# Filling the rows of ones under two bf16 key stacks by DMA instead of by GpSimd memsets

## The diff under test

Each core gets one more input, `ones_rows`, of 3 x 4096 float32 words, each of which holds two bf16 ones. SyncE issues one DMA for each stack, after the copies of q; the one of the second stack waits until the last matmuls of the scan are done, since the buffer shares its memory with theirs. The eight memsets and their waits on GpSimd are gone, and TensorE waits on one semaphore for each stack.

```diff
+            def ones_below(s):
+
+                if s:
+                    sp.wait_ge(y_full, NT)
+                sp.dma_start(g.kst[s][KROWS:KROWS + MROWS, :, :].rearrange("r h t -> r (h t)"),
+                             g.ones_rows.bitcast(BF16)).then_inc(stack_ones[s], 16)
...
                 stack_q(s)
+                ones_below(s)
                 if s:
                     store_max(0)
                 stack_k(s, 0)
...
                 pool.wait_ge(ysq_ready, c + 1)
-                if s:
-                    pool.wait_ge(stack_ones, cc + 1)
                 nc.gpsimd.tensor_tensor(g.ysq2[:, :, :], ...)
...
-                    if s:
-                        heads = slice(HG * cc, HG * (cc + 1))
-                        pool.wait_ge(xs_ready, NXC * SPANS)
-                        pool.wait_ge(cdec_ready, c)
-                        pool.wait_ge(hsq_ready, (NJ - 1) * SPANS)
-                        pool.wait_ge(hacc_ready, NJ * SPANS - 1)
-                        pool.wait_ge(yacc_ready, c)
-                        pool.wait_ge(hss_rstd, s + (1 if cc >= 2 else 0))
-                        pool.memset(g.kst[0][KROWS:KROWS + MROWS, heads, :], 1.0).then_inc(stack_ones, 1)
...
-            pool.wait_ge(stack_ones, TT)
             filled(pool, ("proj", SPANS - 1, TT - 1))
             pool.memset(g.vext[:, :, :, AD:VW], 0.0).then_inc(v_const, 1)
...
             last_root(1)
             last_root(2)
-            pool.wait_ge(y_full, NT)
-            for f in range(TT):
-                if f == 0:
-                    pool.wait_ge(ln_rstd, 2 + len(LAST_TILES))
-                pool.memset(g.kst[1][KROWS:KROWS + MROWS, HG * f:HG * (f + 1), :], 1.0).then_inc(stack_ones, 1)
-            pool.wait_ge(stack_ones, 2 * TT)
             third_part(3)
...
-                pe.wait_ge(stack_ones, TT * (1 + T))
+                pe.wait_ge(stack_ones[0], 16)
+                if T:
+                    pe.wait_ge(stack_ones[1], 16)
```

More of the change, by code:

```diff
@@ L196, in build @@
 def build(nc, u, W_in, conv_w, conv_b, dt_bias, A_log, D_param, norm_w, W_out0, w_gate_up, w_proj,
-          W_qkv, b_qk, b_v, W_out1, b_out1, w_ffn, b_ffn, gamma, beta, own, unseen1, unseen2, out):
+          W_qkv, b_qk, b_v, W_out1, b_out1, w_ffn, b_ffn, gamma, beta, own, unseen1, unseen2, ones_rows, out):
     with ExitStack() as ctx:
@@ L628, in one_sequence @@
     xqT_ready, xgf_ready, xghi_ready, xglo_ready = sem("xqT_ready"), sem("xgf_ready"), sem("xghi_ready"), sem("xglo_ready")
-    stack_ones = sem("stack_ones")
+    stack_ones = [sem(f"stack_ones{s}") for s in range(SPANS)]
     q_loaded = [sem(f"q_loaded{s}") for s in range(SPANS)]
@@ L2063 @@
         args[name] = nc.dram_tensor(f"in_{name}", shape, _mybir.dt.from_np(a.dtype), kind="ExternalInput").ap()
-    for name, shape in (("own", (P, QB)), ("unseen1", (P, SPAN)), ("unseen2", (P, QB))):
+    for name, shape in (("own", (P, QB)), ("unseen1", (P, SPAN)), ("unseen2", (P, QB)), ("ones_rows", (MROWS, AH * SPAN // 2))):
         args[name] = nc.dram_tensor(f"in_{name}", shape, F32, kind="ExternalInput").ap()
@@ L2072, in places @@
         key = _np.arange(SPAN)
-        return {"in_own": (key[:P, None] == token[None, :QB]).astype(_np.float32),
+        return {"in_ones_rows": _np.full((MROWS, AH * SPAN // 2), 0x3F803F80, _np.uint32).view(_np.float32),
+                "in_own": (key[:P, None] == token[None, :QB]).astype(_np.float32),
                 "in_unseen1": _np.where(key[None, :] <= token[:, None], 0.0, NEG).astype(_np.float32),
```

## What the kernel has to compute

```python
xn = _layernorm(x)
x = x + mamba_block(xn, ...) + ternary_swiglu(xn, ...)        # layer 0: chunked state-space scan, D_INNER = 512
xn = _layernorm(x)
x = x + causal_attention(xn, W_qkv, b_qkv, W_out, b_out) + ternary_linear(xn, ...)   # layer 1

# causal attention of layer 1: 16 heads of 16
scores = einsum('bqhe,bkhe->bhqk', q, k) / sqrt(16)
scores = where(causal, scores, -inf)
attn = softmax(scores)
out = einsum('bhqk,bkhe->bqhe', attn, v).reshape(b, l, d) @ W_out.T + b_out
```

## The kernel as it stood

| what | value |
|---|---|
| timed runs, slowest core | 288.36, 289.06, 289.59 us (median 289.06) |
| profiled execution, span of the slowest core | 287.8 us |
| spans of the eight cores in it | 278.8 to 287.8 us |
| TensorE matmul busy | 247.3 us (86%) |
| VectorE busy | 216.7 us (75%) |
| ScalarE busy | 169.3 us (59%) |
| GpSimd busy | 64.8 us (23%) |

### One profiled run, no edit

One profiled execution on the slowest core, in us unless ns is written; L12 is line 12 of the kernel. 1 busy time (PEld: TensorE's weight loads), 2 busy tenths in 40 slices (PEclk: granted clock), 3 DMA queues, 4 the chain that ended last, 5 costly groups with the idle time before them and its releaser, 6 DMA issues. The chain is left out here.

```text
span 287.8 us, 4909 instructions; the slowest of 8 cores (278.8 to 287.8 us)
## 1 busy us (share of the span) xinstructions
PE 247.3 (86%) x1700; PEld 148.2 (51%) x1700; DVE 216.7 (75%) x454; ACT 169.3 (59%) x322; POOL 64.8 (23%) x75
## 2 busy tenths in 40 slices
PE   0278789848989999999997989999797779989994
PEld 0123334414535667884343956888654345555662
DVE  0588999985999999797359999996758855687011
ACT  1599996929899972442797897300344322234661
POOL 3104260001210035421011406655754000000000
PEclk9999688877888888888888888899979955699999
DMA  5999350200002013020000031297012960000000
GB/s 159 302 306 295 86 140 1 75 0 0 0 0 75 23 54 76 0 73 2 0 0 2 2 73 28 53 126 72 0 36 58 120 66 0 3 0 3 21 3 21
DMA packets 12619, 16.96 MB, mean 59 GB/s; under 512 B 2546, under 2 KB 10546, under 8 KB 12338
## 3 DMA queue, kind: packets, MB, share of 16 engines
q1 hardware_dynamic: 12594, 16.64, 25.9%
HBM read 12.39 MB, written 0.29 MB: 44 GB/s over the span
## 5 line engine op out<-in xcount | busy, mean ns | idle before, releaser
L1662 PE MATMUL mm<-xnT,win 128*128 128x512 f32 (+1 forms) x88 | 50.1, 726 | 2.9 <-DMA win<-in_W_in 2.0
L1672 PE MATMUL mm<-xparts,wguT 128*128 128x512 f16 x128 | 35.5, 447 | 5.1 <-DVE h L1514 4.0
L1662 PEld LDWEIGHTS mm<-xnT,win 128*128 128x128 f32 (+1 forms) x88 | 18.2, 213 | 27.4 <-issue 24.4
L1672 PEld LDWEIGHTS mm<-xparts,wguT 128*128 128x128 bf16 x128 | 14.0, 111 | 25.8 <-issue 21.2
L1316 DVE CUSTOM_DVE_ANT_0 hacc<-mm,mask 128x512 bf16<-128x512 f32 x30 | 19.7, 687 | 9.8 <-PE mm L1736 9.8
L905 ACT ACTIVATE arena_b<-arena_b,dtok 128x128 f32<-128x128 f32 x64 | 20.8, 388 | 2.5 <-DVE dtok L1411 2.5
L792 POOL TENSOR_TENSOR hacc<-hacc,hsq 128x512 f32<-128x512 f32 x6 | 7.7, 1292 | 56.1 <-ACT hsq L1090 45.2
L1514 DVE TENSOR_TENSOR h<-hsil,mm 128x512 f32<-128x512 f32 x16 | 10.8, 682 | 12.3 <-ACT hsil L1097 8.2
L804 POOL TENSOR_TENSOR arena_d<-arena_d 128x256 f32<-128x256 f32 x7 | 7.0, 997 | 49.8 <-ACT arena_d L1112 49.8
L1684 PE MATMUL mm<-wpT,arena_c 128*128 128x256 bf16 x128 | 17.2, 298 | 0.0
L1952 PE MATMUL bank_s<-xs_mem,arena_c 128*32 128x128 f32 (+3 forms) x384 | 17.0, 276 | 0.0
(11 more groups left out here) (251 smaller groups left out, 595.4 us busy)
## 6 DMA issues: line engine op xcount, KB each, us to landing
arena_b<-acum_d SPq DMA_DIRECT2D x8, 512.0 KB, 5.2
arena_c<-in_w_gate_up SPq DMA_DIRECT2D x2, 1024.0 KB, 10.6
arena_a<-arena_a SPq DMA_DIRECT2D x12, 128.0 KB, 4.9
arena_b<-arena_a SPq DMA_DIRECT2D x12, 128.0 KB, 6.4
win<-in_W_in SPq DMA_DIRECT2D x1, 1288.0 KB, 15.5
x<-in_u SPq DMA_DIRECT2D x2, 512.0 KB, 11.0
arena_a<-in_w_proj SPq DMA_DIRECT2D x1, 1024.0 KB, 15.5
wqkvT<-in_W_qkv SPq DMA_DIRECT2D x1, 768.0 KB, 10.0
```

The costliest lines, as they stand in the source:

```text
L1662: last = nc.tensor.matmul(bank_of(tile)[0:cols, :], g.win[:, k, c0:c0 + cols], g.xnT[:, k, :], start=(k == 0), stop=(k == KD - 1))
L1672: last = nc.tensor.matmul(bank_of(tile), g.wguT[:, k, col:col + P], part[:, k, :], start=(k == 0 and part is g.xhi), stop=(k == KD - 1 and ...
```

## On the chip

The kernel now needs 1.2% less time.

The kernel after takes a median of 287.35 us (283.85 to 291.20, 20 runs). The kernel before, measured beside it, takes 291.28 us (287.80 to 293.55, 20 runs); its three runs shown ahead of the prediction were among its quicker ones. The ratio is 0.9883, with a 95% interval of 0.9836 to 0.9930: the change takes off 1.2%, or about 3.4 us (2.0 to 4.8 us). It isn't quite 287.35 / 291.28, since every ratio here leaves out the runs in which the cores of one die showed a lower clock and took longer. I had forecast 1.5 us less.

What follows compares the result with a forecast made beforehand. The prediction took the kernel as bound by TensorE up to about 197 us, then by a path through the last xn on VectorE. 289.06 - 1.5 = 287.5 us, taken as 287.4, between 285.6 and 289.2.

Steps and rivals of the forecast that it cites:

- That a fill holds VectorE: Last tile of xn: VectorE's normalisation takes 2.04 us beside GpSimd's fill, 0.41 for the tile before; without fills, 1.63 us sooner.
- the four fills of the first stack, in the scan, cost nothing: Fills on GpSimd between 165 and 197 us, where TensorE's matmuls fill 30.88 of 32 us: removal gives nothing.
- the added DMAs cost nothing: Two SyncE issues of about 0.6 to 0.8 us; the second fits into 3.36 us before the first maxima's store.
- The slower outcome: Ones land slowly in three partitions, delaying maxima's store and k copies 3 us: about 290.6 us; slower by over 0.5%: 0.07.
- The step that failed: Behind the last xn: TensorE gains at most its idle 1.47 us; q, maxima and k copies move along by about 1.5.
- The first term: TensorE's wait for the last tile of xn: its idle 1.47 us is the most it gains from xn being 1.63 sooner.

## Looking back

### Why the prediction was right on the place and the sign, and less than half of the size

**The cause.** The gain is the end of a fill's hold on VectorE, at one instruction, and of what came after it on TensorE. GpSimd began the four fills of the second stack, of 1.8 us and three partitions each, 0.09 us after VectorE had begun to normalise the last tile of the second layer norm (the last tile of xn). That instruction took 2.03 us on each of the eight cores, and takes 0.41 us now. TensorE waited for it, idle for 1.47 us, and on seven of eight cores its granted clock fell to half 1 to 3 us after the idle time had ended, for about 3 or 7 us. From the start of the instruction to the store of the first maxima it took 15.59 us (mean of the cores) and takes 12.15 us: 3.44 us less. The measured times have 3.4 us (2.0 to 4.8; ratio 0.9883, 0.9836 to 0.9930). They are of the slowest core and not of the mean one, so that the two agree this closely is partly chance.

**That a fill holds VectorE** on the last tile, and TensorE behind it, was right. With the four fills of the second stack merely moved behind the last tile, without a DMA of ones, the instruction took 0.41 us and the whole stretch 12.15 us, as in the kernel after; its time was 0.9875 of that before (0.9739 to 1.0011, 4 runs). The Trainium skill (GPSIMD Engine Reference, section Key points) says that GpSimd shares its SBUF interfaces with VectorE, with contention for VectorE's instructions in a two-port mode or with two SBUF inputs; VectorE: DVE Perf Modes, section Mode 2×_2P, counts an f32 tensor_scalar from SBUF to SBUF among those that use both ports. The held instruction is of that kind, and its 2.03 in place of 0.41 us agree. Instructions with two SBUF inputs, which the first page names too, were not slowed by a fill in these traces (the last section has the rows).

**That the four fills of the first stack, in the scan, cost nothing** was right as far as the runs tell: with the first stack's ones alone by DMA the kernel took 1.0008 of the time before (0.9956 to 1.0061, so at most 1.3 us less). With those of the second stack alone the stretch was 12.15 us, all of the gain. The reason that I gave had a slip: only three of these fills lie between 165 and 197 us, and the first is at 160.81.

**That the added DMAs cost nothing** was right: each issue takes 0.45 to 0.53 us, somewhat less than my 0.6 to 0.8, the second in time that SyncE spent waiting for the maxima. TensorE's first matmul that needs the ones comes 4.8 us after the store of the first maxima on every core, before and after. The slower outcome that I had named, ones that land late and hold back the copies of k, did not come.

**The step that failed** is that TensorE gains its idle 1.47 us at most, and that all that follows moves along by about 1.5 us. I took all work behind the idle time as of fixed length. It isn't: from the end of the last tile's normalisation to the first copy of q, and from there to the store of the first maxima, it took 6.12 and 7.44 us before and takes 5.06 and 6.68 after, with the same work in them. These 1.82 us are the clock, which I could have read ahead of time: the windows of before have a granted clock of 0.72 in the 6 us behind the wait. Two experiments show that it is TensorE's idle time which brings this on. With the fills and the hold left as they were, and three matmuls put into TensorE's idle time, the last tile still took 2.03 us, the clock stayed full on all eight cores, the two stretches were 5.06 and 6.68 us, and the kernel took 0.9948 of the time before (0.9908 to 0.9988). With the hold taken away and TensorE made to idle for 1.56 us, the clock fell on all eight cores, the stretches were 7.93 (with the wait in it) and 7.42 us, and the time was that of before (1.0045, 0.9987 to 1.0103). The same late fills without that wait left the clock full. The Trainium skill (TensorE: Matmul & The Clock Gate, section What's actually happening) has the throttled clock as the default state, which activity releases; these traces agree in kind, with 1.47 us of idle time in a stretch of otherwise full work ahead of the fall.

**The first term was a little off as well.** TensorE's idle time is shown as 1.47 us, but the work got ahead by the whole of the hold, even on the one core of before whose clock didn't fall (2.03 + 5.05 = 7.08 us, against 0.41 + 5.06 = 5.47, which is 1.61 less). The shown idle time begins at the end of the third transposition, and in the kernel after the fourth begins 0.16 us before that end (core 4), as the ends of pipelined matmuls are modelled.

**The predicted time** of 287.4 us lies by the measured 287.35, but that is luck: it was reckoned from 289.06 us, and the kernel before has a median of 291.28 over 20 runs. The start was 2.2 us too low and the gain about 2 us too small, and the two cancel. The forecast gain was 0.6%, the measured one 1.2%.

### What to carry to other kernels

Before you cost a fill on GpSimd by whether something waits for it, look at the VectorE instructions that run beside it: one that takes several times as long as its like, and ends with the fill, is held by it, and moving the fill behind it gave the same stretch here as taking it away. An idle gap of TensorE on the critical path has a second price, which is read from the granted clock in the windows behind it; measure it against a core or a kernel in which the same work runs at full clock. Where an input can't come sooner, matmuls in the gap can get back that second part: here they were of no use otherwise, and whether useful ones can be moved there was not tried.

### What the runs showed of the hardware

A gap of about 1.5 us in TensorE's work was enough for its clock to fall to half behind it, on all eight cores in two kernels and on seven of eight in the kernel before. On core 4 of before it did not fall, with the same gap and the same hold, and its stretches were 5.05 and 6.68 us. What sets this core apart isn't known; no run was made for it.

A fill on GpSimd held the f32 tensor_scalar of the last xn, but not a tensor_tensor of VectorE with two SBUF inputs, which takes 1.21 to 1.22 us in all 20 places where the eight cores of before run it beside a fill. Timeline rows of core 6 of before, in the scan:

```profile
160.80 1.21 DVE L1481 TENSOR_TENSOR arena_b<-arena_b,arena_d 128x1024 f32<-128x1024 f32 x1
160.81 1.80 POOL L844 MEMSET arena_a<- 3x2048 bf16 x1 [0.56 <-ACT hsq L1090]
168.12 1.22 DVE L1481 TENSOR_TENSOR arena_b<-arena_b,arena_d 128x1024 f32<-128x1024 f32 x1
174.78 1.69 POOL L804 TENSOR_TENSOR arena_d<-arena_d 128x256 f32<-128x256 f32 x1 [12.17 <-ACT arena_d L1112]
175.80 1.75 DVE L1481 TENSOR_TENSOR arena_b<-arena_b,arena_d 128x1024 f32<-128x1024 f32 x1
```

The same instruction takes 1.21 us beside a fill, 1.22 us with GpSimd idle, and 1.75 us beside a tensor_tensor of GpSimd, which itself takes 1.69 us there and 0.73 at its next call.
